# A fused vision-text block: the end of the token routing, and the stores and row division of the second attention, rearranged

### What is the reference?

```python
h = concat([patches @ Wp + b + pos, txt])        # 16 x 141 x 256
h = h + attention(8 heads of 64, l2-normed q, k) @ Wo
h = h + mixture(8 experts, top 2, silu(gate) * up, down)
h = h + attention(16 heads of 16, rotary)
h = h + expert_choice(16 heads, 1 row each) and a last layernorm
```

### Which lines change?

It has two parts.

**Routing's end.** DVE gives pair T14 its slots before it chooses experts for T16. `gmix`, the difference of the two best logits, is computed right after that choice, not behind the tables. Of the first expert's low weights only the two gate-and-up pieces stand ahead of the first slot rows' low parts; the down weights' piece, and the computation of gates and return slots, come behind them. PE waits for that piece (`down0_low`) ahead of the first down product, and POOL waits for it, in place of the tables, before it overwrites the raw weights.

**Second attention.** SP issues the stores, behind the loads of the image after next. ACT keeps the rest's transposed weights (`keep_wrT`) before the next image's first exponential, not after. The rest's last multiplication, one two-input instruction over 104x32, becomes two instructions over 104x16 that take the reciprocal as a scalar per row. PE's `select1` waits for the main division, whose order the stores on ACT used to ensure.

```diff
             for e in range(1, EXPERTS):   # POOL
-            pool.wait_ge(S("dve_did"), DID["tables_ready"])
+            pool.wait_ge(S("dve_did"), DID["down0_low"])
...
             choose(T14)                   # DVE
+            dve.wait_ge(S("rank_ps"), T14 + 2)
+            step(place_rank(2, 1, 0))
+            give_slots(T14)
             dve.wait_ge(S("gate_ps"), T16 + 2)
             step(keep_logits(T16, 2, 3, 0))
             choose(T16)
-            dve.wait_ge(S("rank_ps"), T14 + 2)
-            step(place_rank(2, 1, 0))
-            give_slots(T14)
+            step(nc.vector.tensor_tensor(gmix, top2[:, :, 1], top2[:, :, 0], ALU.subtract))
+            dve.sem_inc(S("dve_did"), 1)
...
-            for n in range(3):
+            def low_first(n):
                 dve.wait_ge(S("split"), n + 1)
                 w = slice(2048 * n, 2048 * n + 2048)
-                m = nc.vector.tensor_tensor(f32r(wlow[:, EXPW:][:, w]), wraw0[:, w], whigh[:, EXPW:][:, w], ALU.subtract)
-            m.then_inc(S("wexp_ready"), 1)
+                return nc.vector.tensor_tensor(f32r(wlow[:, EXPW:][:, w]), wraw0[:, w], whigh[:, EXPW:][:, w], ALU.subtract)
+            low_first(0)
+            low_first(1).then_inc(S("wexp_ready"), 1)
...
+            low_xT(0, 0)
+            low_xT(1, 1)
+            low_first(2).then_inc(S("dve_did"), 1)
             step(nc.vector.scalar_tensor_tensor(out=shiftf, in0=startf, scalar=float(P), in1=region, op0=ALU.mult, op1=ALU.subtract))
...
-            low_xT(0, 0)
-            low_xT(1, 1)
             hidden(0, 0)
...
+                if j == 1:                # PE, expert_tile
+                    pe.wait_ge(S("dve_did"), DID["down0_low"])
                 down_half(2 * j - 2, 0, before)
...
+            def store_a1(b, s):           # SP
+                sp.wait_ge(S("a1r_ready"), b + 2)
+                for g in range(2):
+                    sp.dma_start(image_rows(ao1_d, P, SEQ, b)[:, :, g * P:(g + 1) * P].rearrange("q o (h d) -> (o h) q d", h=HG), a1r[0:RQ, s, g, :]).then_inc(S(f"a1r_st{s}"), 16)
+                sp.wait_ge(S("a1_ready"), b + 2)
+                sp.dma_start(image_rows(ao1_d, 0, P, b).rearrange("n o d -> n (o d)"), a1m[:, s, :, :].rearrange("p h v -> p (h v)")).then_inc(S(f"a1_st{s}"), 16)
+            load_v1(0, 0)
+            load_v1(1, 1)
+            for b in range(2, IMAGES):
+                load_v1(b, b % 2)
+                store_a1(b - 2, b % 2)
...
                 keep_wT(b, s, 0, first)   # ACT, image1_act
-                if not first:
-                    store_rest(b - 1, 1 - s)
...
                 exp_rest(b)
-                if not first:
-                    store_main(b - 1, 1 - s)
                 keep_wT(b, s, 2, first)
+                keep_wrT(b)
                 if not last:
                     exp1(b + 1, 1 - s, 0)
-                keep_wrT(b)
...
-                nc.vector.tensor_tensor(a1r[0:RQ, s, :, :], a1r[0:RQ, s, :, :], rr[0:RQ, :].unsqueeze(2).to_broadcast([RQ, 2, DH1]), ALU.mult).then_inc(S("a1r_ready"), 1)
+                for g in range(2):        # DVE, divide_rest
+                    m = nc.vector.tensor_scalar(a1r[0:RQ, s, g, :], a1r[0:RQ, s, g, :], rr[0:RQ, g:g + 1], None, ALU.mult)
+                m.then_inc(S("a1r_ready"), 1)
...
                 pe.wait_ge(S("vdiag_ready"), b + 1)   # PE, select1
+                pe.wait_ge(S("a1_ready"), b + 1)
```

More of the change, by code:

```diff
@@ L451, in _, with load_v1 @@
             sp.wait_ge(S("pool_did"), VRAW_ZERO)
-            with sp.Fori(0, IMAGES // 2) as i:
-                for s in range(2):
-                    b = 2 * i + s
-                    sp.wait_ge(S("pv1_ps"), b + 1)
-                    sp.dma_start(v1m[:, s, :, :], image_rows(v1_d, 0, P, b).rearrange("n o (h v) -> n (o h) v", h=H1)).then_inc(S(f"v1_ld{s}"), 16)
-                    sp.dma_start(vraw[0:RQ, s, :], image_rows(v1_d, P, SEQ, b).rearrange("n o c -> o n c").to_broadcast([HG, REST, H1 * V1])).then_inc(S(f"v1_ld{s}"), 16)
+            def load_v1(b, s):
+                sp.wait_ge(S("pv1_ps"), b + 1)
+                sp.dma_start(v1m[:, s, :, :], image_rows(v1_d, 0, P, b).rearrange("n o (h v) -> n (o h) v", h=H1)).then_inc(S(f"v1_ld{s}"), 16)
+                sp.dma_start(vraw[0:RQ, s, :], image_rows(v1_d, P, SEQ, b).rearrange("n o c -> o n c").to_broadcast([HG, REST, H1 * V1])).then_inc(S(f"v1_ld{s}"), 16)
+            def store_a1(b, s):
[9 more added lines that the diff above has]
+                store_a1(b - 2, b % 2)
+            store_a1(IMAGES - 2, 0)
+            store_a1(IMAGES - 1, 1)
             for s in range(2):
@@ L1220, in _ @@
             dve.wait_ge(S("s0_ps"), 2 * IMAGES)
-            for n in range(3):
+            def low_first(n):
                 dve.wait_ge(S("split"), n + 1)
                 w = slice(2048 * n, 2048 * n + 2048)
-                m = nc.vector.tensor_tensor(f32r(wlow[:, EXPW:][:, w]), wraw0[:, w], whigh[:, EXPW:][:, w], ALU.subtract)
-            m.then_inc(S("wexp_ready"), 1)
-            step(nc.vector.tensor_tensor(gmix, top2[:, :, 1], top2[:, :, 0], ALU.subtract))
-            dve.sem_inc(S("dve_did"), 1)
-            step(nc.vector.scalar_tensor_tensor(out=shiftf, in0=startf, scalar=float(P), in1=region, op0=ALU.mult, op1=ALU.subtract))
-            step(nc.vector.tensor_tensor(to_ys, oh, shiftf.unsqueeze(1).unsqueeze(2).to_broadcast([P, TILES, 2, EXPERTS]), ALU.mult))
-            step(nc.vector.tensor_reduce(top2, to_ys, X, ALU.add))
-            step(nc.vector.tensor_tensor(slotf, slotf, top2, ALU.add))
-            step(nc.vector.tensor_copy(ys_slot, slotf))
-            dve.sem_inc(S("dve_did"), 1)
-            dve.wait_ge(S("act_did"), EXP_GATES)
-            step(nc.vector.tensor_scalar(gsum, gmix, 1.0, None, ALU.add))
-            step(nc.vector.reciprocal(gates[:, :, 0], gsum))
-            step(nc.vector.tensor_tensor(gates[:, :, 1], gmix, gates[:, :, 0], ALU.mult))
-            dve.sem_inc(S("dve_did"), 1)
+                return nc.vector.tensor_tensor(f32r(wlow[:, EXPW:][:, w]), wraw0[:, w], whigh[:, EXPW:][:, w], ALU.subtract)
+            low_first(0)
+            low_first(1).then_inc(S("wexp_ready"), 1)
             dve.sem_inc(S("hid_ready"), 2)
@@ L1261, in _ @@
             low_xT(1, 1)
+            low_first(2).then_inc(S("dve_did"), 1)
+            step(nc.vector.scalar_tensor_tensor(out=shiftf, in0=startf, scalar=float(P), in1=region, op0=ALU.mult, op1=ALU.subtract))
+            step(nc.vector.tensor_tensor(to_ys, oh, shiftf.unsqueeze(1).unsqueeze(2).to_broadcast([P, TILES, 2, EXPERTS]), ALU.mult))
+            step(nc.vector.tensor_reduce(top2, to_ys, X, ALU.add))
+            step(nc.vector.tensor_tensor(slotf, slotf, top2, ALU.add))
+            step(nc.vector.tensor_copy(ys_slot, slotf))
+            dve.sem_inc(S("dve_did"), 1)
+            dve.wait_ge(S("act_did"), EXP_GATES)
+            step(nc.vector.tensor_scalar(gsum, gmix, 1.0, None, ALU.add))
+            step(nc.vector.reciprocal(gates[:, :, 0], gsum))
+            step(nc.vector.tensor_tensor(gates[:, :, 1], gmix, gates[:, :, 0], ALU.mult))
+            dve.sem_inc(S("dve_did"), 1)
             hidden(0, 0)
@@ L1338, in _ @@
             dve.sem_inc(S("a1r_ready"), 1)
+            dve.sem_inc(S("a1_ready"), 1)
             def less_max(b, s, u):
```

12 lines of the change are left out of this document (2 added, 10 removed).

### What does the profiler show before the change?

How to read it: one execution, slowest core, us unless ns; L and a number is a source line. 1 busy time by engine, 2 the same in 40 slices (tenths; PEclk the granted TensorE clock), 3 DMA queues, 4 the chain that set the end, 5 groups by cost and what they waited for, 6 DMA issues and landing times.

```text
span 1181.1 us, 22540 instructions
## 1 busy us (share of the span) xinstructions
PE 1008.8 (85%) x7332; PEld 804.7 (68%) x7332; DVE 681.9 (58%) x1596; ACT 420.9 (36%) x884; POOL 326.3 (28%) x238
## 2 busy tenths in 40 slices
PE   7589989888299999999999998597999999585765
PEld 6368867776188888888888887354566666474533
DVE  0466636677834444444444443795778787465556
ACT  1145556663022222222222222244565555253314
POOL 0000000222460541533604100731434343221104
PEclk9799989999599999999999999799899999797977
DMA  7401144321364414144130000542011111200243
GB/s 270 151 36 44 53 152 144 107 94 54 120 172 156 144 42 152 46 148 148 39 127 28 29 27 20 154 144 85 15 40 27 40 27 40 62 30 32 77 159 114
DMA packets 68780, 104.85 MB, mean 89 GB/s; under 512 B 15093, under 2 KB 53717, under 8 KB 66365
## 3 DMA queue, kind: packets, MB, share of 16 engines
q1 hardware_dynamic: 46301, 53.18, 14.6%
q0 software_dynamic: 5904, 34.61, 8.1%
q10 hardware_dynamic: 16496, 15.99, 3.9%
HBM read 74.60 MB, written 30.41 MB: 89 GB/s over the span
## 4 chain that ended last, share of the span: by engine, by line
PE 62%; DVE 18%; issue 5%; DMA 5%; ACT 4%; ACTq 2%; POOL 1%; DVEq 0%; SPq 0%; POOLq 0%
PE psum L1750 20%; PE psum L1765 10%; PE psum L1603 6%; PE psum L1838 4%; PE psum L1758 3%; ACTq L847 2%; DVE wexp L1372 2%; PE psum L1891 2%; DMA h_scratch<-wexp 1%; PE psum L1667 1%; PE psum L1974 1%; PE psum L1915 1%; PE psum L1916 1%; DMA wexp<-in_w_qkvf 1%; DVE work L1346 1%
## 5 line engine op out<-in xcount | busy, mean ns | idle before, releaser
L1251 DVE TENSOR_TENSOR work<-work,psum 128x512 f32<-128x512 f32 x86 | 59.1, 687 | 218.9 <-ACT work L731 218.9
L1750 PE MATMUL psum<-w_high,xT_high 128*128 x344 | 139.5, 405 | 1.1 <-DVE xT_low L1245 1.1
L1750 PE MATMUL psum<-w_low,xT_high 128*128 x344 | 135.3, 393 | 0.0
L1750 PE MATMUL psum<-w_high,xT_low 128*128 x344 | 134.9, 392 | 0.0
L731 ACT ACTIVATE work<-psum 128x512 f32<-128x512 f32 x86 | 51.6, 600 | 207.2 <-PE psum L1750 207.2
L1765 PE MATMUL psum<-w_high,hidT_high 128*128 x344 | 103.7, 301 | 0.6 <-DVE hidT_low L1258 0.6
L1765 PE MATMUL psum<-w_high,hidT_low 128*128 x344 | 96.0, 279 | 0.0
L1765 PE MATMUL psum<-w_low,hidT_high 128*128 x344 | 96.0, 279 | 0.0
L534 POOL TENSOR_TENSOR w_low<-big,w_high 128x6144 fp32r<-128x6144 f32 x7 | 94.3, 13469 | 0.6
L532 POOL CAST w_high<-big 128x6144 fp32r<-128x6144 f32 x7 | 37.3, 5326 | 190.7 <-PE psum L1765 180.7
L1750 PEld LDWEIGHTS psum<-w_low,xT_high 128*128 128x128 f32 x344 | 65.0, 189 | 14.8
(11 more groups left out here) (293 smaller groups left out, 2257.4 us busy)
## 6 DMA issues: line engine op xcount, KB each, us to landing
big<-in_w_gu POOLq DMA_DIRECT2D x7, 2048.0 KB, 8.4
work<-v_scratch SPq DMA_DIRECT2D x32, 256.0 KB
big<-in_w_down POOLq DMA_DIRECT2D x7, 1024.0 KB, 11.0
work<-slot_in_scratch SPq DMA_DIRECT2D x43, 128.0 KB, 2.0
slot_out_scratch<-work ACTq DMA_DIRECT2D x43, 128.0 KB, 1.7
v_scratch<-work SPq DMA_DIRECT2D x18, 256.0 KB, 2.0
work<-in_rope SPq DMA_DIRECT2D x18, 192.0 KB, 2.4
work<-in_patches SPq DMA_DIRECT2D x4, 768.0 KB, 7.5
```

Of the source, the lines that this page charges most:

```text
L1251: nc.vector.tensor_tensor(hid[:, s, :], sil[:, s, :], psum[:, 2 * s + 1, :], ALU.mult).then_inc(S("hid_ready"), 1)
L1750: m = nc.tensor.matmul(psum[:, 2 * half + a, :], f32r(x_[:, s, k, :]), f32r(w_[:, ds(at + k * 2 * F + a * F + half * 512, 512)]), start=(k ...
```

### What were the times without the change?

| | us |
|---|---|
| median of three runs (1184.77 to 1191.11) | 1187.15 |
| the profiled execution's own time | 1182.93 |
| its span | 1181.1 |
| PE busy | 1008.8 |
| DVE busy | 681.9 |
| ACT busy | 420.9 |
| POOL busy | 326.3 |

### Faster or slower?

Faster: a run takes 1.3% less time than it did.

| | before | changed |
|---|---|---|
| median us (runs) | 1187.94 (1184.77 to 1191.11, 4) | 1172.38 (1169.62 to 1174.72, 4) |
| ratio | | 0.9868, 95% interval 0.9831 to 0.9905 |
| span of the profiled execution | 1181.1 | 1167.8 |

What follows compares the result with a forecast made beforehand. The prediction took PE's chain of waits, then PE's busy time in the attention's images, as the bound. Routing's 0.8 plus the attention's 9.7 made 10.5 us saved from the 1187.15 median: 1176.6 us, range 1164 to 1183.

Steps and rivals of the forecast that it cites:

- Routing's end, 0.8 us: From routing's end to the first gate-and-up product: product at about 325.2 instead of 326.02, 0.8 us gained, bounds 0.4 and 1.3.
- the zeros are late next: At routing's end: SP's zeros, waiting for a pad table 1.75 us later, decide the slot read, moving it from 317.87 to 319.6.
- The two waits of PE: Second attention: PE's waits ahead of select1 (0.38 us) and values_rest (0.54) can go, at most 0.89 us an image.
- No image can go below 10.83: Second attention: PE's busy time of 10.83 us in an 11.72 us image was taken as the floor for this change.
- The scalars wait for POOL: Second attention, rest's division: both scalar instructions on DVE wait for POOL instructions; the 7.63 us instance near the end stays.
- the period, 11.03 forecast: Second attention: each image takes 10.83 + 0.2 = 11.03 us instead of 11.72, over 14 steady images 9.7 us gained.
- the lateness behind the scalars: Second attention: DVE's maxima, the rest's exponential and transpose_rest come late by 0.2 us an image, bounds 0 and 0.4.
- The first rival, scalars free of POOL: Second attention: scalars don't wait for POOL, period 10.83, end stall shrinks; 20.5 us gained, 1166.6 us; chance 0.20.
- SP's queue: Rival, second attention: SP's stores and loads become the slower bound, period 12.9, 16.8 us lost, about 1203 us; chance 0.04.

Runs made afterwards that it cites:

- the routing alone: Only the change's routing part, with the attention left as before, against the kernel before: ratio 0.9987.
- the slots together: The changed kernel with T14's slots again given behind the choice for T16, everything else as changed: ratio 0.9870 to the kernel before.
- the division out of PSUM: The changed kernel with the rest's division taken into the mask's multiplication that reads PSUM: ratio 0.9823 to the kernel before.
- the attention alone: Only the change's second-attention part, with routing's end left as before, against the kernel before: ratio 0.9853.
- division out of PSUM and bias add late: The changed kernel with the rest divided in the instruction reading PSUM and POOL's bias add behind the last division: 1156.48 us, ratio 0.9739 to the kernel before.
- the stores on ACT: The changed kernel with stores back on ACT in their old places, SP's loop as before, select1's added wait removed: ratio 1.0066 to the kernel before.

### Why was the prediction right, and where its terms were off?

The forecast was 1176.6 us, with a range of 1164 to 1183, and 1172.38 was measured.

- **Routing's end, 0.8 us: right.** The pad table came 1.86 later (1.75 forecast), the slot read 1.75 later, and the first product 0.74 earlier, here and 0.72 with the routing alone. The reason given, that the zeros are late next, is shown by the slots together: they take 1.6 us off the first product. Removing pieces was worth 2.34 us, and the new order took 1.6 of it back.
- **What becomes of the routing's gain behind the first product was missing.** The term stopped there. The 24 products take 7.4 to 8.6 us by the clock's return, in kernels with either routing, and this hides 0.74 us in any single execution: no run shows these 0.8 us in the whole time.
- **The two waits of PE: right in kind.** Both went. With `keep_wrT` back behind the exponential its wait is 0.51 us again.
- **"No image can go below 10.83": wrong.** That was PE's busy time in an image that has waits. An image without any takes 10.33. Matmuls that start behind a wait look longer in the records: the eight of `select1` 1.11 us behind a wait, 1.02 without in the changed kernel, the first two of `values_rest` 0.44 and 0.38. And the records of neighbours overlap, but only where no wait stands between. The matmuls ahead of `select1` have 1.12 us in the record, before (first line) and with the division out of PSUM (the other two), where `select1` starts 0.95 behind them:

```profile
912.77 1.12 PE L1901 MATMUL psum<-big,wexp 128*104 x4
```

```profile
904.81 1.12 PE L1909 MATMUL psum<-big,wexp 128*104 x4
905.76 1.02 PE L1899 MATMUL psum<-const,work 128*128 128x68 f32 x8
```

Ahead of a wait the last 0.17 of them counts as busy time; ahead of `values_rest` it is 0.16. Busy time of a waiting stretch is no floor for the stretch without the wait.

- **The scalars wait for POOL: right, on thinner grounds than it said.** In 12 of the 13 images between the loop's first and its long stall the first ended 0.03 or 0.04 us behind one of POOL's `L572`, and the second, about 0.4 later, as near behind the next POOL instruction; near the end one lasted 7.58. The Trainium skill was cited for this ("SBUF — State Buffer", "Who interferes with whom"); the trace agrees, down to 104x2 elements, which took 4.63 us in place of 0.17. But the rows ahead of the prediction did not all say so. It took `L1211` (0.19 us from 311.18) as a row with no scatter ending there; a scatter ran beside all of it, and it wasn't held:

```profile
311.05 0.96 POOL L510 DMA_INDIRECT slot_in_scratch<-xbuf,slot  x1 [0.30 <-issue]
```

- **The mis-sized term: the period, 11.03 forecast, 10.71 measured (10.78 with the attention alone).** Two errors work against each other: the floor was 0.50 too high, and the lateness behind the scalars costs 10.71 - 10.33 = 0.38, not 0.2. That they partly cancel is luck: with the floor alone put right the forecast would have been 1169.6, with the lateness alone 1179. Of the loop's 14.8 us, the first 12 periods give 12 x 0.94 = 11.3, the two behind them 0.9 and 1.0, and the last step of the loop 1.3. The forecast had 14 x 0.69 = 9.7. The 1.3 are those of one execution: the same attention had last steps of 16.8 to 18.3, against 18.2 before. What stands by the runs is the period, 14 times 0.94.
- **The first rival, scalars free of POOL, fell,** although the time (1172.38) lies between its 1166.6 and the forecast's 1176.6: the stall of 7.6 us is still there. Without the two kinds of waiting for POOL the kernel takes 1156.5 (division out of PSUM and bias add late).
- **SP's queue never became the bound.** PE waits for no load of SP's in the images of the loop. POOL does wait for them, 6 us an image, in time that it has to spare; its keys (`L572`), beside which the scalars fall, run right behind that.
- **What the prediction didn't see:** the moves of the stores and of the division are not terms to be added. With the scalars the stores must leave ACT (the ratio is 1.0066 if they don't); with a division that doesn't wait they may stay (0.9824). The wait ahead of `select1` came from POOL all along, by way of the division and the stores.

Left open: why the zeros took from 8.6 to 9.3 us, why the clock fell behind five of eight waits of 1.0 to 1.2 us with the stores on ACT, and what the early `keep_wrT` gives by itself, with the stores on ACT and the old division. No kernel was run that separates these.

### What carries over to other kernels?

Here ACT's queue stood still ahead of a store until the store's data were there, and `keep_vT` behind it waited 3.20 us; before moving such a store, look what made its data late. A DVE instruction that ends within 0.05 us of a POOL instruction, again and again, was held by it here, and both ways out worked: take the work to where it reads PSUM (every image 10.33 us), or move POOL's long instruction behind the last such place (the last step 9.2 us, not 16.8). Look behind a stall as well: where PE stood idle for 4 to 6 us at the loop's end, its matmuls behind the stall ran at the lower clock level, and the part from the last step to the loop's end took up to 2.4 us longer by it. And where a chain is shortened, count what the shortening itself delays: here a table for eight writes of zeros that nobody seemed to wait for.

### What did the runs show of the hardware that was not expected?

- An instruction over 104x2 elements with a constant as its scalar took 4.63 us instead of 0.17 beside POOL's add. Beside the same add one with PSUM as first input, a scalar per row and a broadcast mask in SBUF took its usual 0.61 us for two, a sum over 104x256 in SBUF 0.59, and a reciprocal over 104x2 in SBUF 0.17; the form and the sum took as long beside POOL's `L572` in the images.
- Fourteen us of matmuls of zeros held the clock through the first transposes, but not through three pauses of 1.0 to 1.3 us with 0.4 us of work between them.
- With the stores on ACT the granted clock fell behind five of eight waits of 1.0 to 1.2 us ahead of `select1` (to 0.87 as the mean of an image), in a loop in which PE is otherwise busy nearly all the time.
- The same 46 matmuls behind the stall at the loop's end took 2.89 us in one execution and 5.23 in another, by the clock.
